# A shared expert computed with its weights stationary: gate and up come out inner by tokens, the turns go, and the routing products move

**Profile.** One profiled execution on the slowest core, in us unless ns is written; L12 is line 12 of the kernel. 1 busy time (PEld: TensorE's weight loads), 2 busy tenths in 40 slices (PEclk: granted clock), 3 DMA queues, 4 the chain that ended last, 5 costly groups with the idle time before them and its releaser, 6 DMA issues.

```text
span 290.5 us, 5788 instructions
## 1 busy us (share of the span) xinstructions
PE 239.6 (82%) x1632; PEld 152.7 (53%) x1634; DVE 180.6 (62%) x503; ACT 109.1 (38%) x244; POOL 90.0 (31%) x88
## 2 busy tenths in 40 slices
PE   7997940219411989999999999999999999999974
PEld 4975620218300455657474566556655655565563
DVE  4268599999588837354303565666566665666563
ACT  2064399974541073424262232323232223323200
POOL 3000000000003004356122555465547454745420
PEclk9999975555555799999999999999999999999998
DMA  7852000000000450048003998889778977986564
GB/s 274 240 198 117 0 0 1 2 0 0 2 1 10 142 142 2 0 147 296 2 1 113 293 319 273 241 286 335 240 225 302 323 219 223 306 298 202 171 183 138
DMA packets 19532, 45.52 MB, mean 157 GB/s; under 512 B 3510, under 2 KB 9972, under 8 KB 19518
## 3 DMA queue, kind: packets, MB, share of 16 engines
q1 hardware_dynamic: 11984, 36.20, 35.6%
q0 software_dynamic: 5744, 6.95, 11.1%
q10 hardware_dynamic: 1790, 2.20, 2.3%
HBM read 42.44 MB, written 5.24 MB: 164 GB/s over the span
## 4 chain that ended last, share of the span: by engine, by line
PE 65%; DVE 20%; DMA 6%; ACT 3%; issue 2%; POOL 1%; SPq 0%; ACTq 0%; POOLq 0%; DVEq 0%
PE ps L1075 8%; PE ps L1092 8%; PE ps L1109 5%; PE ps L1115 5%; PE ps L1080 4%; PE ps L1088 4%; PE ps L1099 4%; PE ps L999 4%; DMA wi<-in_w_in 3%; PE ps L865 3%; PE ps L967 3%; PE ps L1042 3%; PE ps L963 2%; PE ps L966 2%; PE ps L988 2%
## 5 line engine op out<-in xcount | busy, mean ns | idle before, releaser
L509 POOL DMA_INDIRECT xt<-z_rows,at x28 | 29.9, 1069 | 17.6 <-issue 6.9
L1573 DVE SCALAR_TENSOR_TENSOR inner<-ps,cur,silu_g 128x464 f32<-128x464 f32 x26 | 18.1, 696 | 26.5 <-PE ps L1093 16.2
L735 ACT ACTIVATE xT<-ps 128x256 f32<-128x256 f32 x26 | 10.0, 384 | 57.1 <-PE ps L1042 57.1
L477 POOL PARTITION_ALL_REDUCE gm<-am x10 | 3.5, 362 | 84.4 <-DVE am L1386 14.6
L519 POOL DMA_INDIRECT sums_low<-yrow,at x12 | 19.0, 1585 | 31.8 <-DVE yrow L1581 31.8
L743 ACT ACTIVATE silu_g<-ps 128x464 f32<-128x464 f32 x26 | 14.5, 557 | 29.3 <-PE ps L1093 20.0
L514 POOL DMA_INDIRECT sums_up<-yrow,at x12 | 19.1, 1591 | 16.1 <-ACT cur L756 16.1
L1075 PE MATMUL ps<-b_gu,xT 128*128 (+1 forms) x52 | 23.6, 575 | 0.6 <-issue 0.6
L1528 DVE TENSOR_TENSOR one_hot<-place,slot_b 96x1152 bf16<-96x1152 bf16 x16 | 21.6, 1347 | 3.3 <-issue 3.3
L1092 PE MATMUL ps<-b_gu,xT 128*64 (+1 forms) x52 | 23.0, 565 | 0.0
L1093 PE MATMUL ps<-s_gu,xT 128*64 128x464 f32 x52 | 23.0, 565 | 0.0
(11 more groups left out here) (255 smaller groups left out, 549.3 us busy)
## 6 DMA issues: line engine op xcount, KB each, us to landing
b_gu<-in_w_gate_up SPq DMA_DIRECT2D x14, 696.0 KB, 5.5
s_gu<-in_w_gate_up SPq DMA_DIRECT2D x13, 696.0 KB, 4.1
b_d<-in_w_down SPq DMA_DIRECT2D x13, 384.0 KB, 6.1
s_d<-in_w_down SPq DMA_DIRECT2D x13, 384.0 KB, 5.5
sh_gu<-in_ws_gu SPq DMA_DIRECT2D x2, 696.0 KB, 5.4
xp<-in_patches SPq DMA_DIRECT2D x3, 384.0 KB, 5.8
xp<-in_patches ACTq DMA_DIRECT2D x3, 384.0 KB, 6.6
sums_low<-zrow POOLq DMA_DIRECT2D x1, 1008.0 KB, 6.5
```

What stands on the lines that cost most here:

```text
L509: pool.indirect_dma_start(xt[:, j, :], None, z_rows[:, :], bass.IndirectOffsetOnAxis(at[:, j:j + 1], 0), bounds_check=last_x, oob_is_err=F ...
L1573: dve.scalar_tensor_tensor(inner[:, j, :], ps[:, UP_BANKS[j], 0:INNER], cur[:, j:j + 1], silu_g[:, j, :], ALU.mult, ALU.mult).then_inc(inn ...
```

**Starting point.**

| | before |
|---|---|
| median of 3 | 293.64 us |
| profiled execution, its time | 292.39 us |
| profiled execution, its span | 290.5 us |
| mean granted TensorE clock | 0.897 |
| PE busy | 239.6 us (82%) |
| DVE busy | 180.6 us (62%) |
| ACT busy | 109.1 us (38%) |
| POOL busy | 90.0 us (31%) |
| chain that ended last | PE 65%, DVE 20%, DMA 6%, ACT 3% |

**Task.**

```python
logits = x.astype(jnp.float32) @ Wg.T          # 128 experts
sig = jax.nn.sigmoid(logits)
...
topk_idx = jax.lax.top_k(scores_for_choice, K)[1]     # K = 6, CAP = 192 tokens an expert
...
gu = jnp.einsum('ech,ehf->ecf', xb, W_gate_up)        # routed experts, inner size 464
...
shared = jax.nn.silu(x @ Wsg) * (x @ Wsu) @ Wsd       # inner size 928 = 2 x 464
return (routed + shared).reshape(B, S, H)
```

**Patch.** Gate and up of the shared expert are computed in eight parts of 116 inner columns, with the weights stationary and the tokens moving in two halves of 288. They come out inner by tokens, as the down product wants its stationary side, so the turns, their copies and two semaphores go. The down products of a tile of 128 tokens now run over all eight parts at once, after the last part. Ranks, kept counts and tables stand after parts 2, 3 and 5; the ids stand behind the downs of tiles 0, 1 and 2.

```diff
-STEPS, LAG = 2 * SHARED_TILES + 1, 2
-RANKS_STEP, KEPT_STEP, TABLES_STEP, IDS_STEP = 1, 2, 3, 4
-W_STEP, ROWS_STEP = 3, 5
+SHARED_PARTS, SPAN = 2 * DOWN_PARTS, TOKENS // 2
+RANKS_PART, KEPT_PART, TABLES_PART = 2, 3, 5
+W_PART = 5
...
             def shared_product(part, half):
+                pool.wait_ge(sh_silu, 2 * part + half + 1)
+                pool.wait_ge(sh_u_ready, 2 * part + half + 1)
+                pool.tensor_tensor(sh_iT[:, part, half * SPAN:(half + 1) * SPAN], sh_g[:, half, :], sh_u[:, half, :], ALU.mult).then_inc(sh_in_ready, 1)
...
+            def shared_out_of_psum(part):
+                for half in range(2):
+                    act.wait_ge(sh_gu_done, 4 * part + 2 * half + 2)
+                    if part >= 1:
+                        act.wait_ge(sh_in_ready, 2 * part + half - 1)
+                    act.activation(sh_g[:, half, :], ps[0:DOWN_ROWS, 2 * half, 0:SPAN], ACT.Silu).then_inc(sh_silu, 1)
+                for half in range(2):
+                    act.activation(sh_u[:, half, :], ps[0:DOWN_ROWS, 2 * half + 1, 0:SPAN], ACT.Copy).then_inc(sh_u_ready, 1)
...
+            def shared_gate_up(part):
+                i, c = part // DOWN_PARTS, part % DOWN_PARTS
+                cols = slice(c * DOWN_ROWS, (c + 1) * DOWN_ROWS)
+                for up in range(2):
+                    for half in range(2):
+                        if part >= 1:
+                            pe.wait_ge((sh_silu, sh_u_ready)[up], 2 * part + half - 1)
+                        pe.matmul(ps[0:DOWN_ROWS, 2 * half + up, 0:SPAN], sh_gu[:, i, up, cols], z2T[:, 0, half * SPAN:(half + 1) * SPAN], start=True, stop=False)
+                for half in range(2):
+                    for up in range(2):
+                        some = slice(up * LOWER_D, (up + 1) * LOWER_D)
+                        pe.matmul(ps[0:DOWN_ROWS, 2 * half + up, 0:SPAN], sh_gu[some, i, 2, cols], z2T[some, 1, half * SPAN:(half + 1) * SPAN],
+                                  start=False, stop=True).then_inc(sh_gu_done, 1)
-            def shared_turn(n):
...
+            def shared_down(t):
+                tokens = slice(t * ROWS, min((t + 1) * ROWS, TOKENS))
+                rows = slice(0, ROWS) if t < SHARED_TILES else slice(ROWS - SHARED_REST, ROWS)
+                pe.wait_ge(sh_u_ready, 2 * SHARED_PARTS)
+                if t >= 2:
+                    pe.wait_ge(sh_y_ready, t - 1)
+                for part in range(SHARED_PARTS):
+                    pe.wait_ge(sh_in_ready, 2 * part + 1 + int(tokens.stop > SPAN))
+                    mm = pe.matmul(ps[rows, 3 - t % 2, 0:D], sh_iT[:, part, tokens], sh_d[0:DOWN_ROWS, part // DOWN_PARTS, part % DOWN_PARTS, :],
+                                   start=(part == 0), stop=(part == SHARED_PARTS - 1))
                 mm.then_inc(sh_y_done, 1)
...
+            def ids_of(n):
+                pe.wait_ge(one_hot_ready, 2 * (n + 1))
+                if n:
+                    pe.wait_ge(listed, n)
+                ids()
+            for part in range(SHARED_PARTS):
+                shared_gate_up(part)
+                if part == RANKS_PART:
+                    ranks()
+                if part == KEPT_PART:
                     kept_everywhere()
+                if part == TABLES_PART:
                     tables()
+            shared_down(0)
+            ids_of(0)
+            shared_down(1)
+            ids_of(1)
+            shared_down(2)
+            ids_of(2)
...
             turn_x(0)
-            shared_down(STEPS - 2)
+            shared_down(SHARED_TILES - 1)
             pe.wait_ge(x_loaded[1], 16)
             pe.wait_ge(xT_ready[0], 1)
             turn_x(1)
-            shared_turn(STEPS - 1)
             pe.wait_ge(big_gu_loaded, 16)
-            pe.wait_ge(sh_silu, STEPS)
-            pe.wait_ge(sh_u_ready, STEPS)
             upper_first(0)
             pe.wait_ge(b_low_ready, 1)
             upper_last()
-            shared_down(STEPS - 1)
+            shared_down(SHARED_TILES)
```

More of the change, by code:

```diff
@@ L261, in vit_tower @@
         slots = moe("slots", [128, 2, SHARED_TILES + 1, ROWS])
[L262 to L265, removed]
+        sh_g = moe("sh_g", [DOWN_ROWS, 2, SPAN])
+        sh_u = moe("sh_u", [DOWN_ROWS, 2, SPAN])
+        sh_iT = moe("sh_iT", [DOWN_ROWS, SHARED_PARTS, TOKENS])
         sh_y = moe("sh_y", [ROWS, SHARED_TILES + 1, D])
@@ L308, in vit_tower @@
         sh_gu_done, sh_silu, sh_u_ready, sh_in_ready = sem("sh_gu_done"), sem("sh_silu"), sem("sh_u_ready"), sem("sh_in_ready")
-        sh_T_done, sh_T_ready, sh_y_done, sh_y_ready = sem("sh_T_done"), sem("sh_T_ready"), sem("sh_y_done"), sem("sh_y_ready")
+        sh_y_done, sh_y_ready = sem("sh_y_done"), sem("sh_y_ready")
         sums_stored, rest_zeroed = sem("sums_stored"), sem("rest_zeroed")
@@ L495, in _, with shared_product @@
                                zrow[:, 0:D].unsqueeze(1).to_broadcast([TT, n_tiles, D])).then_inc(added, 16)
[L497 to L503, removed]
+            def shared_product(part, half):
+                pool.wait_ge(sh_silu, 2 * part + half + 1)
+                pool.wait_ge(sh_u_ready, 2 * part + half + 1)
+                pool.tensor_tensor(sh_iT[:, part, half * SPAN:(half + 1) * SPAN], sh_g[:, half, :], sh_u[:, half, :], ALU.mult).then_inc(sh_in_ready, 1)
             last_x, last_up, last_low = pool.to_reg(TOKENS), pool.to_reg(TOKENS), pool.to_reg(2 * SUM_ROWS - 1)
@@ L520, in add_lower @@
                                         bounds_check=last_low, oob_is_err=False, compute_op=ALU.add).then_inc(lower_added, 16)
-            for n in range(STEPS):
-                shared_product(n)
-                if n == 0:
+            for part in range(SHARED_PARTS):
+                for half in range(2):
+                    shared_product(part, half)
+                if part == 0:
                     pool.memset(xt[:], 0.0).then_inc(xt_zeroed, 1)
-                if n == W_STEP:
+                if part == W_PART:
                     pool.wait_ge(wsum_ready, 1)
@@ L531, in _ @@
                     pool.dma_start(z_rows[0:TOKENS, XWIDE:XCOLS].rearrange("(t p) e -> p t e", p=TT), wd[:, :, :]).then_inc(w_stored, 16)
-                if n == ROWS_STEP:
+                if part == SHARED_PARTS - 1:
                     pool.wait_ge(z_stored, 16)
@@ L710, in _, with shared_rows @@
                 act.activation(sig[:, 4 * i:4 * i + n, :], ps[0:TT, 4 + i, 0:n * E].rearrange("p (a c) -> p a c", a=n), ACT.Sigmoid).then_inc(sig_ready, 1)
[L712 to L731, removed]
+            def shared_out_of_psum(part):
[6 more added lines that the diff above has]
+                    act.activation(sh_u[:, half, :], ps[0:DOWN_ROWS, 2 * half + 1, 0:SPAN], ACT.Copy).then_inc(sh_u_ready, 1)
+            def shared_rows(t):
+                act.wait_ge(sh_y_done, t + 1)
+                rows = slice(0, ROWS) if t < SHARED_TILES else slice(ROWS - SHARED_REST, ROWS)
+                act.activation(sh_y[rows, t, :], ps[rows, 3 - t % 2, 0:D], ACT.Copy).then_inc(sh_y_ready, 1)
             def turned_rows(j):
@@ L756, in note_lower @@
                 act.activation(cur[REST:ROWS, 1:2], xt[REST:ROWS, 1, bass.ds(small + XWIDE, 1)], ACT.Copy).then_inc(noted[1], 1)
[L758 to L763, removed]
+            for part in range(SHARED_PARTS):
+                shared_out_of_psum(part)
+            for t in range(SHARED_TILES - 1):
+                shared_rows(t)
             act.wait_ge(tables_ready, 1)
@@ L770, in _ @@
             lower_rows(0)
-            shared_rows(STEPS - 2)
-            shared_turned(STEPS - 1)
+            shared_rows(SHARED_TILES - 1)
             big, small = expert(0), expert(RANKS)
@@ L784, in _ @@
             gated(1)
-            shared_rows(STEPS - 1)
+            shared_rows(SHARED_TILES)
             with act.Fori(0, more) as i:
@@ L954, in _ @@
                     mm.then_inc(logits_done, 1)
[L956 to L970, removed]
-                    for up in range(2):
[L972 to L980, removed]
@@ L1045, in _ @@
             pe.wait_ge(ld_shared, 16 * 4)
-            for n in range(STEPS):
-                shared_gate_up(n)
-                if n == KEPT_STEP:
-                    kept_everywhere()
[L1050 to L1056, removed]
-                    tables()
[L1058 to L1062, removed]
+            def ids_of(n):
[3 more added lines that the diff above has]
+                ids()
+            for part in range(SHARED_PARTS):
+                shared_gate_up(part)
+                if part == RANKS_PART:
+                    ranks()
+                if part == KEPT_PART:
+                    kept_everywhere()
+                if part == TABLES_PART:
+                    tables()
+            shared_down(0)
[4 more added lines that the diff above has]
+            ids_of(2)
             def big_upper(slot, up):
```

**Predicted.** The prediction took TensorE to bound the kernel where the change acts. Terms -3.4 -0.6 +2.4 +0.7 +1.15 +1.4 gave +1.6 us; with some 0.8 us of uncertain waits against it, +0.9 us: 294.5 us, range 292.6 to 296.3.

**After the run.** Run time went up by 0.82%.

The changed kernel takes 297.81 us (median of 20, 294.44 to 301.76), beside 294.17 us for the kernel before in the same comparison (median of 20, 292.82 to 299.60). The ratio is 1.0082, 95% interval 1.0055 to 1.0110: slower by 2.4 us, with 1.6 to 3.2 us in the interval. The ratio leaves out executions more than 1.5% above the fastest of their kernel, 7 of the 20 after and 2 of the 20 before, which is why it is smaller than the quotient of the medians; those lie 3.6 us apart.

What follows compares the result with a forecast made beforehand.

Steps and rivals of the forecast that it cites:

- The shape of the work: Shared gate and up on TensorE: eight parts at 3.3 to 3.45 us, about 27.0 us against 24.6 us, 2.4 us more.
- waiting for its bank: Between gate and up parts: ScalarE needs some 0.35 us for 288 columns, so each next part waits about 0.1 us, 0.7 us.
- nine turns of 0.38 us gone: Shared expert on TensorE: nine turns at 0.38 us are removed, saving 3.4 us.
- The wait for the bank: First down: waits until the last up is copied, two Silus and two copies after the gate, about 1.15 us.
- The one-hots: Ids between the downs: VectorE's one-hots come late, 0.9 us idle, and about 0.5 us before the third.
- The routing: Routing products within the shared expert's stretch: run some 4.7 us later.
- The feared landing of gathered rows and expert weights: Before the first expert product: despite later routing, they should still land ahead of 149 us, where TensorE takes them up.
- uncertain waits that the queues may hide: Sum of the terms: some 0.8 us set against +1.6 us, so +0.9 us was taken.
- likeliest verdict of no change: Whole kernel: within 0.5%, chance 0.54, against 0.16 for faster and 0.30 for slower by over 0.5%.

**Why the prediction was wrong.**

**What the change costs, and the cause.** The kernel became 0.82% slower, 2.4 us; over all executions the medians are 294.17 and 297.81 us. Forecast were 294.5 us, 0.9 us more than before, within 292.6 to 296.3 us; the measured median lies above that. TensorE has less to do in the changed stage, but it now waits for results of other engines at places where the old interleaving of steps, turns and downs kept it fed. Read from its timeline the waits are 1.91 us for PSUM ahead of the first down, 0.87 and 0.43 us for one-hots ahead of the second and third ids, and 1.2 us in which it most likely reads registers, 4.4 us together; before there was one wait of 0.66 us. Against these 3.8 us stand some 1.8 us of saved work (42.3 us of the stage were not waiting before, 40.5 us after, at full clock), which leaves 2.0 us: with the clock held at full, by idle products in the pause, the stage from the first shared product to the first expert product took 44.94 us, and 42.94 us before. Two runs show the two halves of the cause, each alone. With the first down in a PSUM bank of its own the stage took 43.27 us and the kernel 0.9978 of the kernel before (0.9950 to 1.0006); with the ids merely ahead of the downs in place of behind them it took 42.76 us and 0.9988 (0.9937 to 1.0039). Either edit brings the kernel level. In both traces the clock also stayed at 1.00, where it fell in the changed kernel's and made one down 1.7 us longer, so each edit takes out that fall along with waits of its own; against the 44.94 us at full clock they are worth 1.7 and 2.2 us.

**The shape of the work: right.** Forecast were 3.3 to 3.45 us for a part (116 columns of the inner size, all tokens), plus 0.1 us of waiting for its bank, and nine turns of 0.38 us gone. A part took 3.41 us with all waits inside, 26.9 us for eight, where 27.7 us were summed. Using 116 of 128 rows cost about what the forecast took from the column rate, 2.3 us more than the nine steps.

**The wait for the bank: right in kind, too small.** The first down product takes the PSUM bank of the last up, so it waits until ScalarE has copied that out. This was put at 1.15 us, for two Silus and two copies of ScalarE, and measured 1.91 us. The missing 0.76 us came from GpSimd. Its multiply of the routing weights now ran beside VectorE's first one-hot and took 2.58 us in place of 1.47 us, so the products behind it were late, and ScalarE waited for them before the last Silus. With the multiply one part earlier the pause was 1.09 us, but the collision then struck the products themselves (2.67 us for two in place of 1.54 us) and the time was no better. The Trainium skill, page "GPSIMD Engine Reference", section "Specifications", says that GpSimd's interfaces to SBUF are shared with VectorE and contended by its instructions with two SBUF inputs. The trace agrees: the one-hots have two such inputs, and beside the multiply they stretched too, from 1.35 to 1.87 us and from 0.55 to 1.82 us.

**The one-hots: right.** The ids products wait between the downs for VectorE's one-hots: 0.9 and about 0.5 us were forecast, 0.87 and 0.43 us measured.

**The register loads: left out.** Before the first turned rows TensorE reads two values into registers. Before, it did so while a down product still ran and no gap showed. After, it came to them right behind ids that had waited for a one-hot, with nothing queued, and 1.1 us of its time passed as "issue". That was so in every run with the ids behind the downs (1.10 to 1.15 us), and it was gone with the ids ahead of them, a down being in the queue. It was not the landing of the gathered rows, which are turned next: they landed 3.0 to 4.1 us after their gather was issued, and the turned rows started 4.8 to 6.4 us after it. That it is the register loads is read from the order of the instructions and from the constant size; no run moved them alone.

**The clock: left out.** In the profiled execution the first down took 4.21 us in place of 2.5 us, with the granted clock at 0.59, after 1.91 us without a product. Idle products in the pause kept it at 1.00 and the down at 2.55 us. What this costs in the mean is open, as the timings speak both ways. By the ratios the kernel with the idle products gained nothing (1.0080 and 1.0082 of the kernel before, each within 0.3%). By the medians over all executions it lies 1.6 us above the kernel before, and the changed kernel 3.6 us; and its profile lost 1.0 us at the end of the kernel, in a wait for sums read back, which hides part of a gain. The mean granted clock of the executions, in the median 0.890 for the changed kernel and 0.897 both for the kernel before and with the idle products, points to a fall that is usual: one like that of the trace lowers it by 0.006.

**The routing: later than forecast.** It was to run some 4.7 us later. Counted from the first shared product the tables product came 4.5 us later, but the first ids, which stand behind a whole down, 13.1 us. The feared landing of gathered rows and expert weights was no matter even so: the first expert product waited for neither.

**The step that failed** is the sum of the new waits. The terms summed to +1.6 us, and 0.8 us were taken off for "uncertain waits that the queues may hide", which made +0.9 us and a likeliest verdict of no change. The queues hid none of the waits. The wait for the bank was 0.8 us longer than its term, and the 1.2 us of register loads had no term; the parts came in 0.8 us lower. That makes +2.8 us at full clock, where 2.0 us were measured in the stage and 2.4 us by the ratio; where the other 0.4 to 0.8 us were saved is not traced. The fall of the clock, 1.7 us in the profiled execution, had no term either.

**What to carry to other kernels.**

When steps that interleave are split into one phase of producing and one of consuming, count the waits at the seam: here the first consumer waited 1.91 us for the last producer's whole tail, and not at all with a PSUM bank of its own. Put a small product that starts a chain on another engine ahead of the large one, not behind it, so that the chain runs beside the large one. And do not discount a wait in a sum unless a row shows queued work that covers it; one wait removed can let the engine run into the next: with both edits, the own bank and the ids ahead, TensorE waited 1.98 us for a one-hot, its clock fell, and the kernel was only level with the one before (1.0002, 0.9953 to 1.0051).

**What the runs showed of the hardware.**

The granted clock of TensorE can fall in the middle of a stage that is otherwise dense. In the profiled executions it fell to about half after pauses of 1.91 and 1.98 us, each behind a stretch at full clock, and the next down (16 products) took 4.2 us in place of 2.5 us; after pauses of 1.65, 1.54 and 1.09 us in other runs it stayed at 1.00. The Trainium skill, page "TensorE: Matmul & The Clock Gate", section "What's actually happening", says that the gate follows how busy the engine has recently been; the traces agree in that the fall went away when the pause was filled.

GpSimd and VectorE slowed each other when GpSimd multiplied and VectorE compared from SBUF at the same time: a pair of GpSimd products went from 1.54 to 2.66 us, GpSimd's multiply of the routing weights from 1.47 to 2.58 us, and VectorE's small one-hot from 0.55 to between 1.14 and 1.82 us. The multiply took 1.47 us again in the run where it stood one part earlier, clear of the one-hots.
